# Neighbourhood attention: values projected once per pixel, split in float16, and fetched as 10x10 tiles by transfers

**Profile.** One profiled execution on the slowest core, in us unless ns is written; L12 is line 12 of the kernel. 1 busy time (PEld: TensorE's weight loads), 2 busy tenths in 40 slices (PEclk: granted clock), 3 DMA queues, 4 the chain that ended last, 5 costly groups with the idle time before them and its releaser, 6 DMA issues.

```text
span 292.8 us, 5487 instructions; the slowest of 8 cores (290.8 to 292.8 us)
## 1 busy us (share of the span) xinstructions
PE 253.8 (87%) x2103; PEld 170.3 (58%) x2103; DVE 209.3 (71%) x469; ACT 132.5 (45%) x256; POOL 70.2 (24%) x102
## 2 busy tenths in 40 slices
PE   1977969899999599998799896989999998899982
PEld 0324546555666255775576475677888855467641
DVE  2686699954989768878688866567777852368762
ACT  0068133654661525232316345466666632058882
POOL 8602000211311111220204011023222242044642
PEclk9995888999999899999799997588999999999999
DMA  6830000000000000000000000000000000000112
GB/s 164 197 59 2 0 1 0 2 0 2 1 0 0 2 1 1 2 0 0 2 0 0 0 2 2 1 3 2 2 2 2 3 2 0 0 1 26 34 45 64
DMA packets 3681, 4.62 MB, mean 16 GB/s; under 512 B 2246, under 2 KB 3303, under 8 KB 3607
## 3 DMA queue, kind: packets, MB, share of 16 engines
q1 hardware_dynamic: 3656, 4.27, 5.9%
HBM read 3.07 MB, written 1.20 MB: 15 GB/s over the span
## 4 chain that ended last, share of the span: by engine, by line
PE 53%; DVE 28%; ACT 7%; issue 6%; POOL 2%; DMA 2%; POOLq 0%; DVEq 0%; ACTq 0%
PE bank L694 11%; PE bank L766 6%; PE bank L795 6%; PE bank L606 6%; PE bank L784 5%; PE bank L841 3%; DVE pl L1167 3%; DVE al L1304 2%; DVE exw L1295 2%; PE bank L846 2%; DMA x<-in_x 2%; DVE rx L1167 2%; PE bank L655 2%; DVE mx L1278 2%; PE bank L673 2%
## 5 line engine op out<-in xcount | busy, mean ns | idle before, releaser
L694 PE MATMUL bank<-qkh,wch 128*98 128x419 f16 x156 | 55.7, 357 | 0.1
L694 PE MATMUL bank<-qkl,wch 128*98 128x419 f16 x156 | 55.4, 355 | 0.0
L694 PE MATMUL bank<-qkh,wcl 128*98 128x419 f16 x156 | 55.1, 353 | 0.0
L573 POOL TENSOR_TENSOR qkl<-pl,qkh 128x465 f16<-128x465 f32 x18 | 19.5, 1085 | 108.4 <-ACT qkh L888 108.4
L1309 DVE TENSOR_TENSOR vl<-bank,vh 100x388 f16<-100x388 f32 x49 | 25.2, 557 | 11.5 <-ACT vh L888 11.3
L606 PE MATMUL bank<-x 96*128 96x512 bf16 x73 | 23.1, 470 | 6.6 <-DMA x<-in_x 6.6
L694 PEld LDWEIGHTS bank<-qkh,wch 128*98 128x98 f16 x156 | 20.2, 130 | 12.1 <-issue 3.1
L985 ACT ACTIVATE ex<-ex,sc 98x392 f32<-98x392 f32 x12 | 7.5, 623 | 40.3 <-DVE ex L1281 40.3
L694 PEld LDWEIGHTS bank<-qkh,wcl 128*98 128x98 f16 x156 | 20.2, 129 | 9.3
L841 PE MATMUL bank<-w1t 96*128 96x384 bf16 x116 | 25.1, 326 | 0.0
L694 PEld LDWEIGHTS bank<-qkl,wch 128*98 128x98 f16 x156 | 20.1, 129 | 7.8
(11 more groups left out here) (200 smaller groups left out, 528.5 us busy)
## 6 DMA issues: line engine op xcount, KB each, us to landing
out<-xo SPq DMA_DIRECT2D x7, 168.0 KB, 2.1
ah<-in_L_conv_w_dm SPq DMA_DIRECT2D x1, 600.2 KB
pl<-in_L_conv_w_dm SPq DMA_DIRECT2D x1, 600.2 KB, 12.7
x<-in_x SPq DMA_DIRECT2D x1, 504.0 KB, 5.7
x<-in_x SPq DMA_DIRECT2D x1, 336.0 KB, 6.3
x<-in_x SPq DMA_DIRECT2D x2, 168.0 KB, 7.0
ws<-in_L_ffn_W SPq DMA_DIRECT2D x2, 144.0 KB
ws<-in_L_conv_w_qkv SPq DMA_DIRECT2D x1, 108.0 KB
```

Of the source, the lines that this page charges most:

```text
L573: e.tensor_tensor(qkl[:, k, :], pl[:, k, :], qkh[:, k, :], ALU.subtract).then_inc(qk_lo, 1)
L694: last = e.matmul(conv_bank(gg), wt[:, weight(k, part), y * 2 * NO:(y + 1) * 2 * NO], rhs, start=(part == 0 and y == 0 and term == 0), sto ...
```

**Timings so far.**

| what | value |
| --- | --- |
| time, median of 3 runs | 295.89 us (295.66 to 296.27) |
| span of the profiled execution, slowest core | 292.8 us (all cores: 290.8 to 292.8) |
| TensorE matmul busy | 253.8 us (87%) |
| VectorE busy | 209.3 us (71%) |
| ScalarE busy | 132.5 us (45%) |
| GpSimd busy | 70.2 us (24%) |
| chain that ended last | TensorE 53%, VectorE 28%, ScalarE 7% |
| DMA | 3681 packets, 4.62 MB |
| granted clock of TensorE, median of the cores of each die | 0.939 and 0.942 |

**Task.**

```python
def layer0(x, w_qkv, b_qkv, w_dm, b_dm, bias_table, w_proj, b_proj):   # x: (8, 96, 56, 56); 3 heads of 32, WIN 7, PAD 3
    qkv = einsum('oc,bchw->bohw', w_qkv, x) + b_qkv
    q, k, v = ...                                                    # 3 heads each
    qk = concatenate([q * scale, k], axis=1)                         # per head, 64 channels
    attn = conv(qk, w_dm, 7x7, padding 3) + b_dm + bias_table        # 49 logits per head and pixel
    attn = softmax(attn, axis=2)
    v_pad = pad(v, 3 pixels of zeros on every side)
    vw = stack([v_pad[..., i // 7:i // 7 + H, i % 7:i % 7 + W] for i in range(49)])
    out = sum(vw * attn)                                             # over the 49 neighbours
    return einsum('oc,bchw->bohw', w_proj, out) + b_proj

x = x + layer0(group_norm(x), ...)
t = tokens(x)
t = t + linear_attention(layer_norm(t), ...)      # no softmax: q (k^T v)
t = t + quantised_ffn(layer_norm(t), ...)         # float8 inputs, hidden 384
```

**Modification.** The value weights, scaled by a power of two, are transposed once (`v_bound`, `v_turn`). During the convolution `values` multiplies pairs of padded image rows (124 pixels) by them, seven groups of four pairs; ScalarE writes the high and VectorE the low float16 part side by side into one buffer. The SyncE queue stores this image to DRAM, copies it into 14 overlapping strips of 10 columns, and fetches for each chunk the blocks' tiles, 100 neighbours on the partitions, into a ring of five buffers. `value_sum` reads the tiles there, in three groups of 10, 9 and 9 blocks; its eviction takes from the sums of each head only the 32 rows of that head's values, and `project` is one product. `windows`, the strips in SBUF and `ph` are gone; `gram` comes one chunk later, and the order is adapted.

```diff
-AV = (("value_sum", 0, 0), ("windows", 0, 2), ("windows", 0, 3), ("project", 1), ("tok_split", 2),
-      ("value_sum", 0, 1), ("tok_n", 2), ("residual", 1), ("windows", -1, 0), ("value_sum", 0, 2), ("tok_t", 1),
-      ("value_sum", 0, 3), ("windows", -1, 1), ("gram", 2))
+AV = (("value_sum", 0, 0), ("gram", 3), ("tok_split", 2), ("value_sum", 0, 1), ("project", 1), ("tok_n", 2),
+      ("residual", 1), ("value_sum", 0, 2), ("tok_t", 1))
+ONCE = {1: [("soft_exp", UNITS - 2), ("soft_exp", UNITS - 1)], 4: [("probs", UNITS - 2), ("probs", UNITS - 1)]}
...
-    out += [("turn", 0), ("windows", 0)]
-    out += [("evac", NH - 1, INF)]
-    out += [("turn", 1), ("turn", 2), ("spin", 8), ("soft_max", g), ("soft_max", g + 1), ("spin", 8), ("soft_exp", g),
-            ("soft_exp", g + 1), ("turn", 3), ("spin", 6), ("probs", g), ("windows", 1), ("probs", g + 1),
-            ("windows", 2), ("spin", 7), ("turn", 4), ("windows", 3), ("turn", 5), ("windows", 4), ("spin", 7), ("windows", 5)]
-    for k in range(NCH + 2):
+    out += [("token_pads",), ("evac", NH - 1, INF), ("spin", 8), ("soft_max", g), ("soft_max", g + 1), ("spin", 8), ("soft_exp", g),
+            ("soft_exp", g + 1), ("spin", 6), ("probs", g), ("probs", g + 1), ("spin", 5), ("soft_max", g + 2), ("soft_max", g + 3)]
+    for k in range(NCH + 3):
...
         @block.sync
+            for o in (0, HP * WP * VC - edge):
+                e.dma_start(bass.AP(v_dram, o, [[edge // 93, 93], [1, edge // 93]]), zeros[0:93, 0:edge // 93])\
+                 .then_inc(border_in, 16)
+            e.wait_ge(v_lo, NCH)
+            for p0, p1 in ((0, 112), (112, 2 * WP)):
+                e.dma_start(bass.AP(v_dram, edge + p0 * VC, [[VC, p1 - p0], [2 * WP * VC, H // 2], [1, VC]]),
+                            ring[2][p0:p1, :, :]).then_inc(image_in, 16)
+            e.wait_ge(border_in, 16 * 2)
+            e.wait_ge(image_in, 16 * 2)
+            e.dma_start(bass.AP(s_dram, 0, [[HP * QW * VC, NB1], [QW * VC, HP], [1, QW * VC]]),
+                        bass.AP(v_dram, 0, [[T * VC, NB1], [WP * VC, HP], [1, QW * VC]])).then_inc(strips_in, 16)
+            e.wait_ge(strips_in, 16)
+            for t in range(NCH):
+                if t == 3:
+                    e.wait_ge(xf_ok, XF_OPS * (NH - 1) + XF_READY[INF])
+                elif t >= RING:
+                    e.wait_ge(z_mm, ZG * (t - RING + 1))
+                for br in range(2):
+                    for p0, p1 in ((0, 96), (96, NQ)):
+                        e.dma_start(ring[t % RING][p0:p1, br * NB1:(br + 1) * NB1, :],
+                                    bass.AP(s_dram, ((2 * t + br) * T * QW + p0) * VC, [[VC, p1 - p0], [HP * QW * VC, NB1], [1, VC]]))\
+                         .then_inc(ring_in[t % RING], 16)
...
         @block.tensor
+            def values(n):
...
+                for k in range(4):
+                    o = (PAD + 2 * (4 * n + k)) * WP
+                    last = e.matmul(value_bank(n)[0:2 * WP, k * C:(k + 1) * C], xp[:, o:o + 2 * WP], wvt[:, :],
+                                    start=True, stop=True)
+                last.then_inc(v_mm, 1)
...
             def value_sum(zg):
+                b0, b1 = ZSUB[sub]
+                if sub == 0:
+                    ring_filled(e, t)
...
+                v = ring[t % RING][0:NQ, :, :].rearrange("p b c -> p (b c)")
+                for b in range(b0, b1):
+                    o = (b - b0) * NH * T * T
+                    m = 128 if b < CB - 1 else C
+                    high, low = v[:, b * VC:b * VC + m], v[:, b * VC + C:b * VC + C + m]
+                    for n, (a, w) in enumerate(((ah, high), (al, high), (ah, low))):
+                        last = e.matmul(z_ps[zg % 2][0:m, o:o + NH * T * T], w, a[0:NQ, t * CB + b, :],
+                                        start=(n == 0), stop=(n == 2))
                 last.then_inc(z_mm, 1)
             def project(t):
-                for h in range(NH):
-                    last = e.matmul(proj_ps[0:C, 0:CP], ph[:, h, :], zv[:, :, h * T * T:(h + 1) * T * T],
-                                    start=(h == 0), stop=(h == NH - 1))
-                last.then_inc(proj_ok, 1)
+                e.matmul(proj_ps[0:C, 0:CP], wpt[:, :], z_sb[:, t % 2, :], start=True, stop=True).then_inc(proj_ok, 1)
...
         @block.scalar
+            def values(n):
+                e.wait_ge(v_mm, n + 1)
+                copy(value_t(n, 0), value_v(n)).then_inc(v_hi, 1)
             def value_sum(zg):
-                n0, n1 = (4 * NH * T * T * b for b in ZSUB[sub])
-                copy(z_sb[:, t % 2, n0:n1], z_ps[zg % 2][0:CA, 0:n1 - n0]).then_inc(z_ok, 1)
+                b0, b1 = ZSUB[sub]
+                for h in range(NH):
+                    r = slice(h * HD, (h + 1) * HD)
+                    scaled(z_sb[r, t % 2, :].rearrange("p (b n) -> p b n", n=T * T)[:, b0:b1, :],
+                           z_ps[zg % 2][r, 0:(b1 - b0) * NH * T * T].rearrange("p (b m) -> p b m", m=NH * T * T)
+                           [:, :, h * T * T:(h + 1) * T * T], sc[r, v_back:v_back + 1]).then_inc(z_ok, 1)
...
         @block.vector
-            def windows(q):
-                e.wait_ge(vh_ok, q + 1)
-                e.tensor_tensor(vl[:, q % VR, :, 0:CA], win_v(q), vh[:, q % VR, :, 0:CA], ALU.subtract)\
-                 .then_inc(vl_ok, 1)
+            def v_bound():
+                e.wait_ge(w_in, 16 * NW)
+                scr = s_value[:, 0, :]
+                e.scalar_tensor_tensor(scr, wv[:, :], -1.0, wv[:, :], ALU.mult, ALU.max).then_inc(vs_ok, 1)
+                e.wait_ge(vs_ok, 1)
+                e.tensor_reduce(sc[0:C, v_sum:v_sum + 1], scr, axis=AX.X, op=ALU.add).then_inc(vs_ok, 1)
...
+                e.tensor_scalar(s_value[:, 1, :], wv[:, :], sc[0:C, v_scale:v_scale + 1], 128.0, ALU.mult, ALU.mult)\
+                 .then_inc(vs_ok, 1)
+            def values(n):
+                e.wait_ge(v_hi, n + 1)
+                e.tensor_tensor(value_t(n, 1), value_v(n), value_t(n, 0), ALU.subtract).then_inc(v_lo, 1)
```

More of the change, by code:

```diff
@@ L75 @@
 SR = CP // W + 2 * PAD
-VR = 6
 X_PIECES = ((0, 3), (3, 5), (5, 6), (6, 7))
[L78 to L83, removed]
+ZSUB = ((0, 10), (10, 19), (19, 28))
+ZG = len(ZSUB)
+VC = 2 * C
+RING = 5
+PREP_SLOTS = ((0, 1), (0, 2), (1, 1), (1, 2), (1, 3), (1, 4), (2, 0), (2, 1))
+NPREP = len(PREP_SLOTS)
 WPART, WFREE = 112, NO * KH * NO // 112
@@ L117, in order @@
     out += [("w", ZERO), ("spin_raw", 16), ("qk", 0, 0), ("low", ZERO), ("comb", HALF)]
[L118 to L121, removed]
+    early = {(0, 0): [("w", HALF), ("qk", 0, 1), ("comb", TWO), ("xf", 0, 1)], (0, 1): [("xf", 0, 2)], (0, 2): [("xf", 0, 3)], (0, 5): [("values", 0), ("xf", 1, 0)],
+             (0, 6): [("values", 2)], (1, 0): [("values", 4), ("xf", 1, 1)], (1, 1): [("values", 6)], (1, 5): [("xf", 2, 0)], (2, 0): [("xf", 2, 1)]}
+    late = {(0, 0): [("comb", MTWO)], (0, 1): [("comb", ONE)], (0, 2): [("comb", MONE), ("bias",)],
+            (0, 3): [("raw", 1, 1), ("v_bound",)], (0, 4): [("raw", 1, 3), ("v_turn",)], (1, 0): [("values", 5)], (1, 1): [("xf", 1, 2)], (1, 3): [("xf", 1, 3), ("raw", 2, 1)],
             (1, 4): [("raw", 2, 3)], (2, 1): [("xf", 2, 2)], (2, 3): [("xf", 2, 3)],
-            (0, 5): [("strip", 2)], (0, 6): [("strip", 3)],
-            (2, 6): [("strip", 4)]}
+            (0, 5): [("values", 1)], (0, 6): [("values", 3)]}
     mid = {(0, 3): [("raw", 1, 0)], (0, 4): [("raw", 1, 2)], (1, 3): [("raw", 2, 0)], (1, 4): [("raw", 2, 2)]}
@@ L164, in order @@
             if 0 <= t < NCH:
-                if what == "windows":
-                    out += [("windows", t * 7 + q) for q in range(*ZSUB[m[0]]) if t * 7 + q >= 6]
-                elif what == "value_sum":
+                if what == "value_sum":
                     out += [("value_sum", t * ZG + m[0])] + ONCE.get(t * ZG + m[0], [])
@@ L203, in build @@
         wt_ps = (PS[3], PS[4])
-        pt_ps = PS[4]
         prep_ps = PS[7]
-        win_ps, z_ps = (PS[2], PS[0], PS[1]), PS[6:8]
-        proj_ps, tok1_ps, gram_ps = PS[5], PS[3], PS[4]
+        value_ps = (PS[6], PS[4])
+        z_ps = (PS[7], PS[0])
+        proj_ps, tok1_ps, gram_ps = PS[5], PS[2], PS[1]
         tok_t_ps = PS[5]
@@ L230, in build @@
         wpt = sb("wpt", [C, C])
-        ph = sb("ph", [CA, NH, C])
         bo = sb("bo", [2 * NO, NH]); bdm = sb("bdm", [2 * NO, 1])
@@ L248, in build @@
         ones = sb("ones", [128, 128])
-        sc = sb("sc", [128, 12])
+        sc = sb("sc", [128, 16])
+        wvt = sb("wvt", [CA, C])
         gk = sb("gk", [128, NP]); wsc = sb("wsc", [128, NP])
         wmax = sb("wmax", [WPART, 1])
-        strips = [sb(f"strip{t}", [CA, NB1 * SR * QW]) for t in range(STRIPS - 1)]
+        ring = [sb(f"ring{t}", [NQ if t < 2 else 2 * WP, CB, VC], F16) for t in range(3)]
+        v_dram = nc.dram_tensor("v_image", (HP, WP, VC), F16)
+        s_dram = nc.dram_tensor("v_strips", (NB1, HP, QW, VC), F16)
         with ExitStack() as conv_ctx:
@@ L261, in build @@
```

(123 more changed lines are left out.)

56 lines of the change are left out of this document (10 added, 46 removed).

**Forecast.** The prediction took the tokens' normalisation, no longer TensorE, to set the value stage's period, and summed 295.9 - 25.5 + 4 = 274.4, said as 274 us. Its range was 264 to 289 us, with faster at 0.87.

**Outcome.** Run time went down by 2.5%.

The changed kernel took 289.32 us (median of 5 runs, 287.67 to 294.05) against 295.9 us. The ratio is 0.975, with a 95% interval of 0.972 to 0.978: faster by 2.5%, some 7 us. Two of the five runs were disturbed; the ratio leaves them out, and by it the changed kernel stands at about 288.5 us.

A forecast was written before the change was run, and what follows sets the result against it.

The forecast's parts named there:

- Two terms of the sum: Whole kernel: 25.5 us off for value stage and seam, 4 us added for the convolution, from 295.9 to 274.4 us.
- the tokens' normalisation sets about 5.5 us a chunk: Value stage: a one-bank loop of 5.3 us replaces TensorE as limit; chunks fall from 8.05 to 5.5 us.
- Nine part-evictions under 332 ns each: Value stage: evicting the sums in nine parts takes under 332 ns each, under 3.0 us a chunk.
- give back 25.5 us: Value stage and seam: seven chunks give 18 us, the last projection 1.5, the seam and first chunks about 6.
- A lower clock: TensorE's new gaps: a lower clock would at worst keep about the old period, near 292 us; no separate chance given.
- The convolution is charged 4 us: Convolution stage: small products, seven subtractions (3.9 us of VectorE) and the bound's short operations cost 4 us.
- the 28 small products were put at 2.4 us: Convolution stage: 28 added small float32 products take 2.4 us of TensorE.
- The transfers, at 55 ns a packet: Value tiles' transfers: 10 us a chunk; five chunks ready near 170 us, the last near 195, just ahead of use.
- packets of 76 ns: Transfers: at 76 ns a packet, the previous kernel's mean, the time would be near 289 us; no separate chance given.

**Why the prediction was wrong.**

The forecast was 274 us and the time 289.32 us; a gain of 21.5 us was forecast, and about 7 came. The direction and the way of the gain were right: what was won came from the value stage, which without the window transposes is no longer limited by TensorE and takes 63.8 us instead of 77.6. Two terms of the sum failed. The convolution lost 8.8 us where 4 were charged, mainly by the order of the new operations, and the value stage was summed up at full clock, while TensorE ran at 1.2 GHz for some 30 of its 63.8 us.

- *The value stage loses TensorE's limit, and the tokens' normalisation sets about 5.5 us a chunk.* Right in the main. Chunks had come every 8.05 us; at the higher clock they now come every 5.2 to 6.0 us. This is the main cause of what was won. It is read from the two traces; no run undid this part alone. That every second chunk takes 6.0 us stands on the chain as ScalarE's nine part-evictions in a row, with the copy of the tokens behind them, for which the projection waits; there it is ScalarE's row, and not the loop of the normalisation alone, that sets the time.
- *Nine part-evictions under 332 ns each, under 3.0 us.* Too low: 371 ns for 144 and 386 ns for 160 elements of 32 partitions, 3.4 us a chunk. Fewer elements than the 192 that had taken 332 ns before the change did not make them shorter.
- *The value stage and the seam ahead of it, from the last convolution product to the first sum, give back 25.5 us.* Wrong: 13.8 and 2.9, 16.7 in all. The step that failed is the sum at full clock. A lower clock was named as a way to keep the old period, and no price was put into the sum. In the trace TensorE ran at 1.2 GHz for 20 us at the head and 10 us in the tail. In an execution with idle products (products without use) put into TensorE's gaps at the head, one core kept 2.4 GHz from the first sum to the attention and needed 57.3 us; a core whose clock fell in the tail alone needed 61.2. The tail's warming products, which have no use but to keep the clock up, made it worse: twelve of them stood on the chain, at 2.0 us for each six, and with them left out of the changed kernel the time fell to 284.92 us and the last chunk came 5.4 us behind the one before it instead of 10.7. The low clock did not restore the old period of 8.05 us; it made this last chunk long. At the head its price is smaller: cores where it fell there too needed 61.8 to 63.6 us, and filling the first gap gave about 1.5 us. Measured by the core that needed 57.3 us, the low clock makes 6.5 of the 8.8 us that the stage and seam fell short; the rest lies in periods of up to 6.0 instead of 5.5 us and the first chunks, and was not separated.
- *The convolution is charged 4 us.* Wrong: it grew by 8.8 us, from 126.0 to 134.8. The charge took the operations' own time and left out the order: VectorE stood 7.1 us in five waits for ScalarE's copies of TensorE's products, with the next head's transform behind the longest of them in its queue. The Trainium skill, "PSUM — Partial Sum Buffer", section "Engine vs sequencer instructions", calls the queues of ScalarE, VectorE and GpSimd strictly first in, first out; the trace agrees, with 3.4 us of waiting ahead of a transform that follows it in the list. With the same operations in another order, the low halves one stage later in the list, the convolution took 129.0 us and the kernel 281.53 us. So the order made 5.8 of the 8.8 us, some 0.6 of it, an estimate, through a mean granted clock that rose with it from 0.95 to 0.97. The other 3.0 us stay open: they are not simply the seven groups' work, as with six of the groups left out the convolution still took 129.4 us on the one core that the run's fill did not disturb. One term of the charge was mis-sized as well: the 28 small products were put at 2.4 us of TensorE; they came as 56 records, eight in about 1.0 us, some 7 us, and how much of that the convolution felt was not separated.
- *The transfers, at 55 ns a packet, come just ahead of their use.* The side was right, and with room: the average was 48 ns over packets of all sizes, and none of TensorE's waits in the value stage was for a transfer. For packets of 76 ns the prediction had named a time near 289 us; that the kernel took about that is chance, as its packets took 48 ns.

The two failing terms make up the gap: 4.8 us in the convolution and 8.8 in stage and seam are 13.6 of the 14.1 us between 274.4 and 288.5, the changed kernel's time by the ratio. But they do not simply come off again: with the reordering, the idle products and the tail without its warming products together the kernel took 284.15 us, more than the 281.53 us of the reordering alone, as on five of the eight cores the clock then stayed at 1.2 GHz into the next stage, which took 27.0 instead of 20.5 us. Of the three cores that were spared this, two had a span of 271.8 us, where the slowest had 281.4; the time is that of the slowest.

**What to carry to other kernels.**

When small steps that hop from TensorE to ScalarE to VectorE are put into a full stage, price the place in each engine's order, not only the operations: here the order made 5.8 of the 8.8 us that the convolution lost. When TensorE stops being the limit, go through the stage once more at its lower clock, and look at which warming products will then stand on the chain. A gain on one core does not show in a time taken from the slowest of eight.

**What the runs showed of the hardware.**

- With a GpSimd fill of 5,376 float16 elements a partition (4.57 us) begun meanwhile, a VectorE operation of 7 elements, 290 ns on a core where the two did not meet, took 5,634 ns and ended with the fill. The Trainium skill, "SBUF — State Buffer", section "SBUF: two separate sides", describes a pair of ports shared by VectorE, in some of its operations, and GpSimd, which the one that starts first holds for its whole instruction while the other is fully blocked. The blocking agrees with this row; the order does not show in it, as by the records the VectorE operation began 1.0 us before the fill.
- In one execution of one program the granted clock fell between 195 and 199 us on four cores and not on four others, and in the tail on seven of eight: 57.3 to 63.6 us for the same instructions, and the four cores lie on both dies.
